# Second attention of a two-layer network: each head's rows in a row group of the array of their own

## The diff under test

Head `j` of a group gets the partitions from `32 j`: 24 rows of high and low halves, in `L` and in `R` alike, and two more rows in the scores (ones in `L`, the high and the low half of the negated maxima in `R`). The zero rows are gone, and `L` has no axis of heads any more. The maxima are made in the order of half, then head (before: head, then half), still in three banks in turn. The loads of a group are 24 of 8 rows each (before: 12 of 8 rows and 3 of 32), and the maxima's rows are loaded in two transfers for each half instead of one. `R` is zeroed as `L` is.

```diff
-    MR = 3 * HG * DK
+    MR = 3 * DK
+    HR = 3 * DK + 2
...
-        L = [sb("attn1b", f"L{i}", [P, HG, N], R32) for i in range(2)]
+        L = [sb("attn1b", f"L{i}", [P, N], R32) for i in range(2)]
...
-                    sp.dma_start(L[par][MR + j:MR + 2 * HG:HG, j, :].bitcast(F32), ONE[0:2, :].bitcast(F32)).then_inc(sem["lr"], 16)
+                    sp.dma_start(L[par][32 * j + MR:32 * j + MR + 2, :].bitcast(F32), ONE[0:2, :].bitcast(F32)).then_inc(sem["lr"], 16)
 
             def load_lr(g, par):
-                for r, (l, q) in enumerate(((phd, phd), (phd, pld), (pld, phd))):
-                    sp.dma_start(R[par][HG * DK * r:HG * DK * (r + 1), :].bitcast(F32),
-                                 q[bass.ds(g * 32, 32), :]).then_inc(sem["lr"], 16)
-                    for j in range(HG):
-                        rows = slice(HG * DK * r + DK * j, HG * DK * r + DK * j + DK)
-                        sp.dma_start(L[par][rows, j, :].bitcast(F32), l[bass.ds(g * 32 + j * DK, DK), :]).then_inc(sem["lr"], 16)
+                for dst, thirds in ((L, (phd, phd, pld)), (R, (phd, pld, phd))):
+                    for r, third in enumerate(thirds):
+                        for j in range(HG):
+                            rows = slice(32 * j + DK * r, 32 * j + DK * r + DK)
+                            sp.dma_start(dst[par][rows, :].bitcast(F32),
+                                         third[bass.ds(g * 32 + j * DK, DK), :]).then_inc(sem["lr"], 16)
...
-                sp.dma_start(R[par][MR:MR + 2 * HG, TB * half:TB * half + TB].bitcast(F32),
-                             md[half][par].rearrange("x j q -> (x j) q")).then_inc(sem["m_r"], 16)
+                for x in range(2):
+                    sp.dma_start(R[par][MR + x:P:32, TB * half:TB * half + TB].bitcast(F32),
+                                 md[half][par, x]).then_inc(sem["m_r"], 16)
...
-                    half, c4, j, h = u // 32, (u % 32) // 8, (u % 8) // 2, u % 2
+                    half, c4, h, j = u // 32, (u % 32) // 8, (u % 8) // 4, u % 4
...
                 for jj in range(2):
-                    last = mm((PA, PB)[pair][:, TB * jj:TB * jj + TB], L[par][0:MR + 2 * HG, 2 * pair + jj, P * kc:P * kc + P],
-                              R[par][0:MR + 2 * HG, TB * half:TB * half + TB], start=True, stop=True)
+                    rows = slice(32 * (2 * pair + jj), 32 * (2 * pair + jj) + HR)
+                    last = mm((PA, PB)[pair][:, TB * jj:TB * jj + TB], L[par][rows, P * kc:P * kc + P],
+                              R[par][rows, TB * half:TB * half + TB], start=True, stop=True)
...
-                    c, j, h = u // 8, (u % 8) // 2, u % 2
-                    mm(mb, L[gp][0:MR, j, P * c:P * c + P], R[gp][0:MR, TB * h:TB * h + TB],
+                    c, h, j = u // 8, (u % 8) // 4, u % 4
+                    mm(mb, L[gp][32 * j:32 * j + MR, P * c:P * c + P], R[gp][32 * j:32 * j + MR, TB * h:TB * h + TB],
                        start=True, stop=True).then_inc(sem["mx"], 1)
```

More of the change, by code:

```diff
@@ L233, in build_program @@
         ML = [sb("attn1", f"ML{i}", [HG * 4, P], R32) for i in range(2)]
-        ONE = nc.alloc_sbuf_tensor_at("ONE", [P, N], R32, offset=base + 54 * KB + 32 * KB)
+        ONE = sb("attn1b", "ONE", [P, N], R32)
         F1 = E1 * 2 * P
@@ L388, in _ @@
             sp.dma_start(B2[:], a["b2"][0:E1]).then_inc(sem["w2_in"], 16)
-            sp.wait_ge(sem["l_zero"], nth(0, 2))
+            sp.wait_ge(sem["l_zero"], nth(0, 4))
             for par in range(2):
                 for j in range(HG):
-                    sp.dma_start(L[par][MR + j:MR + 2 * HG:HG, j, :].bitcast(F32), ONE[0:2, :].bitcast(F32)).then_inc(sem["lr"], 16)
+                    sp.dma_start(L[par][32 * j + MR:32 * j + MR + 2, :].bitcast(F32), ONE[0:2, :].bitcast(F32)).then_inc(sem["lr"], 16)
             def load_lr(g, par):
-                for r, (l, q) in enumerate(((phd, phd), (phd, pld), (pld, phd))):
-                    sp.dma_start(R[par][HG * DK * r:HG * DK * (r + 1), :].bitcast(F32),
-                                 q[bass.ds(g * 32, 32), :]).then_inc(sem["lr"], 16)
-                    for j in range(HG):
-                        rows = slice(HG * DK * r + DK * j, HG * DK * r + DK * j + DK)
-                        sp.dma_start(L[par][rows, j, :].bitcast(F32), l[bass.ds(g * 32 + j * DK, DK), :]).then_inc(sem["lr"], 16)
+                for dst, thirds in ((L, (phd, phd, pld)), (R, (phd, pld, phd))):
[4 more added lines that the diff above has]
+                                         third[bass.ds(g * 32 + j * DK, DK), :]).then_inc(sem["lr"], 16)
             def store_halves(b):
@@ L510, in _ @@
             pool.wait_ge(sem["d_x"], nth_free(0, NT - 1))
-            for t, v in ((L[0], 0.0), (L[1], 0.0), (ONE, 1.0)):
+            for t, v in ((ONE, 1.0), (L[0], 0.0), (R[0], 0.0), (L[1], 0.0), (R[1], 0.0)):
                 pool.memset(t[:].bitcast(F32), v).then_inc(sem["l_zero"], 1)
@@ L523, in _ @@
                 pool.memset(t[:], 1.0).then_inc(sem["l_zero"], 1)
-            pool.wait_ge(sem["l_zero"], nth(0, 4))
+            pool.wait_ge(sem["l_zero"], nth(0, 6))
             def value_columns(g, par):
@@ L1052, in out_half @@
                 fn(OSB[k // 8][:], bank(7), copy).then_inc(sem["osb"], 1)
-            act.wait_ge(sem["lr"], 16 * (2 * HG + 15))
             exps(0, 0)
@@ L1294, in scores @@
                 if kc == 0 and pair == 0:
-                    pe.wait_ge(sem["m_r"], g * 32 + 16 * (half + 1))
+                    pe.wait_ge(sem["m_r"], g * 64 + 32 * (half + 1))
                 pe.wait_ge(sem["exq"], nth_free(g * 32, 2 * (k - 1) + pair))
                 for jj in range(2):
-                    last = mm((PA, PB)[pair][:, TB * jj:TB * jj + TB], L[par][0:MR + 2 * HG, 2 * pair + jj, P * kc:P * kc + P],
-                              R[par][0:MR + 2 * HG, TB * half:TB * half + TB], start=True, stop=True)
+                    rows = slice(32 * (2 * pair + jj), 32 * (2 * pair + jj) + HR)
+                    last = mm((PA, PB)[pair][:, TB * jj:TB * jj + TB], L[par][rows, P * kc:P * kc + P],
+                              R[par][rows, TB * half:TB * half + TB], start=True, stop=True)
                 last.then_inc(sem["sc"], 1)
@@ L1322, in pslot @@
                     if u == 0:
-                        pe.wait_ge(sem["lr"], (g + ahead) * (15 * 16) + 16 * (2 * HG + 15))
-                    c, j, h = u // 8, (u % 8) // 2, u % 2
-                    mm(mb, L[gp][0:MR, j, P * c:P * c + P], R[gp][0:MR, TB * h:TB * h + TB],
+                        pe.wait_ge(sem["lr"], (g + ahead) * (24 * 16) + 16 * (2 * HG + 24))
+                    c, h, j = u // 8, (u % 8) // 4, u % 4
+                    mm(mb, L[gp][32 * j:32 * j + MR, P * c:P * c + P], R[gp][32 * j:32 * j + MR, TB * h:TB * h + TB],
                        start=True, stop=True).then_inc(sem["mx"], 1)
```

## The computation

```python
p = einsum('bsd,ed->bse', x, Wv) + bv            # 4 x 1024 x 128
q = k = v = p.reshape(b, s, 16, 8).transpose(0, 2, 1, 3)
scores = einsum('bhqd,bhkd->bhqk', q, k) / sqrt(8)
out = einsum('bhqk,bhkd->bhqd', softmax(scores), v)
```

## Baseline

| | before |
|---|---|
| time, median of 3 | 1832.5 us (1832.04 to 1833.61) |
| the profiled execution's own time | 1828.42 us |
| its span | 1826.6 us |
| granted TensorE clock, mean | 0.949 |
| TensorE busy | 1686.6 us (92%) |
| VectorE busy | 1425.6 us (78%) |
| ScalarE busy | 1092.3 us (60%) |
| GpSimd busy | 309.7 us (17%) |

### Its profile

The page is one execution under the profiler, slowest core; times in us unless marked ns, Lnnn a source line. Parts: engine busy times, 40 slices in busy tenths (PEclk is TensorE's granted clock), DMA queues, the critical chain, the costliest instruction groups (busy, mean ns, idle before and its releaser), DMA issues.

```text
span 1826.6 us, 30717 instructions
## 1 busy us (share of the span) xinstructions
PE 1686.6 (92%) x7976; PEld 1085.5 (59%) x7976; DVE 1425.6 (78%) x2708; ACT 1092.3 (60%) x1458; POOL 309.7 (17%) x190
## 2 busy tenths in 40 slices
PE   4686779999999956999999999999999999999998
PEld 4564558767767645555555555555555554777776
DVE  5878689888888877888888888888888881666666
ACT  2222358777777733366666666666666667555555
POOL 0221200000000033200000000000000002777786
PEclk8878879999999967699999999999999999999999
DMA  6000168888899831010100001001101102233321
GB/s 188 9 6 9 26 146 161 170 163 165 164 168 164 157 113 72 19 31 31 30 24 21 22 30 30 30 30 30 30 24 30 30 13 63 82 82 86 84 82 53
DMA packets 98491, 131.05 MB, mean 72 GB/s; under 512 B 35760, under 2 KB 46328, under 8 KB 98056
## 3 DMA queue, kind: packets, MB, share of 16 engines
q1 hardware_dynamic: 89232, 113.77, 28.1%
q10 hardware_dynamic: 9216, 16.78, 3.1%
HBM read 113.25 MB, written 16.65 MB: 71 GB/s over the span
## 4 chain that ended last, share of the span: by engine, by line
PE 57%; DVE 1%; issue 1%; DMA 0%; POOL 0%; ACT 0%; POOLq 0%; DVEq 0%; SPq 0%; ACTq 0%
PE PD L1311 14%; PE PC L1325 11%; PE PA L1298 7%; PE PB L1298 7%; PE PD L1325 4%; PE PC L319 2%; PE PC L321 1%; PE PB L319 1%; PE PC L320 1%; PE PB L321 1%; PE PB L320 1%; PE PA L321 1%; PE PA L319 1%; PE PA L320 1%; DVE MX L861 1%
## 5 line engine op out<-in xcount | busy, mean ns | idle before, releaser
L861 DVE TENSOR_REDUCE MX<-PC 128x1 f32<-128x512 f32 x704 | 459.5, 683 | 102.6 <-PE PC L1325 102.6
L1047 ACT ACTIVATE EX<-PA 128x1024 f32<-128x1024 f32 x256 | 262.0, 1023 | 285.2 <-PE PA L1298 256.6
L1325 PE MATMUL PC<-R,L 96*128 96x512 f32 x704 | 297.0, 447 | 2.2 <-ACT GTT L1039 2.0
L1311 PE MATMUL PD<-EX,VA 128*32 128x512 f32 x2048 | 273.6, 606 | 0.6 <-ACT EX L1047 0.6
L1047 ACT ACTIVATE EX<-PB 128x1024 f32<-128x1024 f32 x256 | 260.5, 1018 | 0.2 <-PE PB L1298 0.2
L1325 PEld LDWEIGHTS PC<-R,L 96*128 96x128 f32 x704 | 128.6, 193 | 181.4 <-DVE MX L861 162.8
L559 POOL TENSOR_TENSOR HF<-AH,GB 128x512 f32<-128x512 f32 x128 | 209.5, 1640 | 156.5 <-DVE AH L904 156.2
L861 DVE TENSOR_REDUCE MX<-PD 128x1 f32<-128x512 f32 x320 | 218.0, 681 | 19.0 <-PE PD L1325 19.0
L767 DVE TENSOR_TENSOR HF<-SU,GB 128x512 f32<-128x512 f32 x256 | 176.9, 691 | 59.2 <-DMA GB<-gd 38.4
L997 ACT ACTIVATE HH<-HF 128x512 fp32r<-128x512 f32 (+1 forms) x264 | 165.4, 627 | 44.1 <-DVE HF L767 41.1
L904 DVE SCALAR_TENSOR_TENSOR AH<-PB,COL,S 128x512 f32<-128x512 f32 x128 | 95.9, 750 | 117.9 <-ACT S L1092 111.5
(11 more groups left out here) (238 smaller groups left out, 2726.2 us busy)
## 6 DMA issues: line engine op xcount, KB each, us to landing
GB<-gd SPq DMA_DIRECT2D x512, 128.0 KB, 6.4
GB<-gd ACTq DMA_DIRECT2D x64, 256.0 KB, 3.3
od<-OSB SPq DMA_DIRECT2D x32, 256.0 KB, 2.1
R<-phd SPq DMA_DIRECT2D x32, 128.0 KB
L<-phd SPq DMA_DIRECT2D x128, 32.0 KB
WUL_RAW<-in_w_up SPq DMA_DIRECT2D x1, 2080.0 KB, 10.0
X<-in_x SPq DMA_DIRECT2D x4, 512.0 KB, 7.7
W1R<-in_w SPq DMA_DIRECT2D x2, 1024.0 KB
```

The costliest lines, as they stand in the source:

```text
L861: nc.vector.tensor_reduce(MX[gp][:, half, j, c4, h:h + 1], mb, AX.X, ALU.max).then_inc(sem["red"], 1)
L1047: fn(EX1[(2 * k + pair) % 4][:], (PA, PB)[pair][:], ACT.Exp, scale=SCALE).then_inc(sem["exq"], 1)
L1311: last = mm(bank(7)[32 * j:32 * j + 32, :], VA[par][:, kc, j, :], EX1[(2 * k + j // 2) % 4][:, TB * (j % 2):TB * (j % 2) + TB], start=(kc ...
L1325: mm(mb, L[gp][0:MR, j, P * c:P * c + P], R[gp][0:MR, TB * h:TB * h + TB], start=True, stop=True).then_inc(sem["mx"], 1)
```

## On the chip

Run time went up by 14.7%.

The kernel became slower: 2102.3 us (2096.3 to 2103.1) against 1832.3 us, a ratio of 1.147 with a 95% interval of 1.144 to 1.150. That is 270 us more.

A forecast was written before the change was run, and what follows sets the result against it. TensorE bounds the second attention at 3.06 us a round; after the change VectorE would, at 2.56 plus 0.1 plus 0.05, about 2.70. Over 256 rounds that takes 92 us off 1832.5: 1740 us, range 1703 to 1805.

The forecast's parts named there:

- The clock is already full there, so nothing is to be won from it.: Second attention: TensorE sets the pace at 3.06 us a round with its clock already full, so no gain from clock.
- The way to slower: Second attention: TensorE with few rows and more pauses loses full clock; round about 3.9 us, kernel some 2050; chance 0.13.
- Score pairs run side by side in separate row groups: Second attention: the two score matmuls of a pair run side by side, saving 0.22 us a pair, 0.44 a round.
- A round of 2.70 us at full clock: Second attention: with VectorE as the limit, a round takes about 2.7 us instead of 3.06.
- Loads 1 to 2 us late in each group: Second attention: 24 small loads a group instead of 15 may stall a group by 1 to 2 us.
- The sum: Second attention: 2.56 us plus 0.1 plus 0.05, about 2.7 us a round; over 256 rounds 92 us off 1832.5.

## Looking back

### Why the prediction was wrong

The main cause of the measured outcome is the granted clock of TensorE. With few rows of the array at work it stays at its half level, 0.50, through the whole second attention but its last group, where it was 1.00 before. A round (four maxima, four scores, eight products) takes 4.18 us instead of 3.07, and over the 240 rounds that make maxima this is 266 of the 270 us. The number that shows the cause: in the kernel before, with its loads and order unchanged and with nothing side by side, letting the scores read 26 rows instead of 104 and the maxima 24 instead of 96 gave clock 0.50 and 2456.0 us (1821.9 us before). With 64 rows it was 0.50 and 2467.3 us. The other way round, the changed kernel with its matmuls over 128 and 120 rows again had clock 1.00 and took 1847.9 us.

- **"The clock is already full there, so nothing is to be won from it."** This step failed: the forecast took the full clock for a fixed property of the stage and reckoned its round of 2.70 us at it. The clock went with the padded rows that the change removes: 1.00 with them, 0.50 without. The zero rows cost no time (64 rows gave the same round as 26 and 24, 5.56 us, at the same clock) and kept the array at work.
- **The way to slower.** The forecast said that few rows and more pauses would lose the full clock, with a round of 3.9 us and 2050 us, at a chance of 0.13. This was the right mechanism with the wrong weight, and sized short: 4.18 us and 2102.3 us. The missing 0.3 us a round is as long as a wait that its 3.9 us did not name, TensorE's for VectorE: 14.7 us in 200 us, or 48 rounds. Of its two conditions the rows are enough: with few rows and TensorE busy for 200 of 200 us the clock was 0.50 as well. They are not all of it, since the prologue of the kernel before, with maxima of 96 rows at VectorE's pace (10 matmuls in 5 us), also ran at 0.50. The forecast's evidence was misread: it took the low clock of the page before for that of a TensorE 30% busy. The three slices with clock 6, 7 and 6 show it busy for 5, 6 and 9 tenths, so a busy TensorE at a low clock was already to be seen there. The Trainium skill ("TensorE: Matmul & The Clock Gate", Part 1) ties the clock to how busy TensorE has been; here a TensorE busy without a gap stayed at 0.50 with 64 rows or fewer, so busy time as the profile counts it isn't enough, and the measurement decides.
- **Score pairs run side by side in separate row groups.** Right. Four matmuls of four row groups (32 rows of the array each) started within 0.02 us. The Trainium skill ("TensorE: Matmul & The Clock Gate", Part 3) says that matmuls at different tile positions of the array, as in distinct row groups, run concurrently, and the trace agrees on that.
- **A round of 2.70 us at full clock.** Right as far as seen: when 32 full-row matmuls ahead of the first group had raised the clock, two rounds took 2.69 and 2.71 us before it fell back. That run took 2093.5 us, since only the first rounds had the clock.
- **Loads 1 to 2 us late in each group.** Right at full clock: with all rows back, each group waited 1.4 to 1.7 us for its loads, 21 to 26 us in all. In the changed kernel as measured they cost nothing visible, since slower rounds hide them.
- **The sum.** The forecast added up VectorE's 2.56 us, 0.1 for late loads and imperfect interleaving and 0.05 for hand-overs, and took 92 us off. It would have been too large even at full clock. The two rounds of 2.70 us held no wait for a load, so such waits come on top: (3.07 - 2.70) x 240 less 26 is some 63 us off, an estimate from these two rounds and the waits of the run with all rows back.

Halfway is not the answer either. With only the scores in row groups, the clock was 1.00 but the kernel took 1915.8 us (1831.8 us before), since each change between matmuls of 96 rows and of 26 costs about 0.2 us. Left open: how rows and time at work together set the clock, and whether it goes by the rows that are read or by how many of the four row groups a matmul takes (96 rows take three, 64 take two; no run tells these apart). Also open is whether enough full-row work could be added with profit. Two full-row matmuls a round left the clock at 0.50 and took 2622.3 us.

### What to carry to other kernels

Rows of zeros in a matmul cost no time here and were what kept TensorE's clock at its full level. Before removing them, look at the granted clock of the stage, ask which of its matmuls fill the array, and price the change at either level. The busy share does not answer this: TensorE counted as busy for more than nine tenths of the stage at either clock. Packing small contractions into row groups paid only while the clock held (2.70 us a round instead of 3.07), so try it with the clock of the stage in view. Interleaving few-row and full-row matmuls one by one made the kernel slower even at full clock.

### What the runs showed of the hardware

- The granted clock goes by rows as well: without a gap in TensorE's work it stayed at 0.50 for the length of the stage with 26 and 24 rows and with 64, and it was 1.00 with 104 and 96. Rows that are zero in the weights (`L`) count, while the same rows of `R` held values.
- It falls in mid-stage too: after a burst had raised it, it was 1.00 from 745 to 755 us, 0.82 in the 5 us of few-row rounds behind and 0.50 from 760 us on.
- A change between matmuls of 96 and of 26 rows costs about 0.2 us at full clock (starts 0.43 us apart instead of 0.23), the length of a weight load (0.19 us), which was not under way ahead of the change. At half clock a pair of 26 rows followed a matmul of 128 rows after 0.72 us instead of 0.43.
